# A DLRM feature-interaction tower: a ninth feature by one-hot lookup from the second wide tile on, a Gram buffer of one tile, two z buffers, three index slots

## The chip, the core and the metric

The kernel runs on one core of a Trainium2 chip. The metric is the device time of one execution in microseconds (us), median of several runs; lower is better.

## What is computed

For each of 2048 samples there are 27 features of 128 numbers: `r_bottom_output` (feature 0) and one row from each of 26 embedding tables. The 351 dot products of feature pairs, and feature 0 itself, go through three dense layers, all in float32:

```python
e = jnp.stack([tbl_0[ids[:, 0]], ..., tbl_25[ids[:, 25]]], axis=1)
all_emb = jnp.concatenate([bottom_output[:, None, :], embeddings], axis=1)
gram = jnp.einsum('bfd,bgd->bfg', all_emb, all_emb)
z = gram[:, _TRIU_I, _TRIU_J]                      # 351 per sample
h = jnp.concatenate([z, r_bottom_output], axis=1)  # 479
h = jnp.maximum(h @ W_top1 + b_top1, 0.0)          # 512
h = jnp.maximum(h @ W_top2 + b_top2, 0.0)          # 256
y = h @ W_top3
```

## The kernel before, in words

**Tiles.** A tile is 128 samples (16 of them), a pair is two tiles (8, numbered 0 to 7, `LAST` is 7), a wide tile is two pairs (4, index `q`). Tile `p` (0 or 1) of pair `i` is written (i, p).

**Two ways to fetch a row.** Eighteen features are gathered: GpSimd (POOL) issues one indirect DMA for each feature of each tile (line 317, 288 of them) into `rows[p]`, which holds one tile for either p. TensorE turns them group by group (`turn`, six groups of at most four features), and VectorE copies each group to `embT` (`place_group`; in the first pair ScalarE does). A group of (i, p) may be gathered only when the same group of (i-1, p) has been turned. The other eight features come from tables of 1000 rows that lie in SBUF as two parts, `parts`, a rounded value and the rest. For a wide tile, VectorE builds a one-hot matrix from the wide tile's indices (`build_onehot`, line 481), and TensorE multiplies it with the parts (`look_up`, line 347). One lookup is two halves; a half is four one-hot instructions and eight matmuls. There are three one-hot buffers (`BUILT`), so VectorE is at most three halves ahead. ScalarE takes each result out of PSUM (`stage_lookup`), then issues the load of the indices that will use the same slot of `ids_wide`, four lookups later (line 236).

**Gram, packing, dense layers.** `grams(i, p, h)` makes the dot products of half a tile in PSUM bank h. `move_gram` on ScalarE copies them to `gram`, which holds both tiles of a pair. Once both tiles are there, SyncE (SP) packs the upper triangle into `z` with nine DMAs (`pack`, line 283), and `mlp(i)` uses it.

**The order.** It is written by hand. I call stretch i what lies between the end of `mlp(i-2)` and the end of `mlp(i-1)`. On TensorE it is `look_up_phase(i)`: grams (i-1, 1), the halves of the stretch and the turns of (i, 0), mixed; then `mlp(i-1)`, with grams (i, 0) and the turns of (i, 1) mixed in. Odd stretches look up the set `SETS[0]` of wide tile (i+1)/2 (k = 0), even ones `SETS[1]` of wide tile i/2 (k = 1): four lookups, eight halves, in each of stretches 1 to 6. Stretch 7 (`look_up_phase(LAST)`) has none. VectorE builds the first three halves of a stretch during the dense layers of the stretch ahead, and five during the lookups. ScalarE's order in an odd stretch is: `move_gram` of (i-1, 1), two halves; `place_lookups`; `stage_lookup` of the first and second lookup; and so on. `stage_lookup` frees the PSUM bank that the lookup after the next needs. Before stretch 1 comes a start-up stretch in which the tables arrive, are split into parts, and wide tile 0 is looked up (lines 592 and 499); the raw tables land in `gram`, which is still free.

Of the kernel before, what the change touches and what calls it, by code (L numbers as in the profile page):

```python
# [18 lines left out]
SETS = ((12, 22, 19, 20), (8, 17, 26, 24))  # L19
LOOKED_UP = SETS[0] + SETS[1]  # L20
GATHERED = [f for f in range(1, F) if f not in LOOKED_UP]
# [15 lines left out]

GROUPS = evenly_spaced(GATHERED, GROUP)
NG = len(GROUPS)
NL = len(LOOKED_UP)  # L40
FIRST = [0, len(SETS[0]), NL]
# [17 lines left out]
WIDE_SLOTS = 4  # L59
BUILT = 3  # L60
assert NL % WIDE_SLOTS == 0
# [20 lines left out]
def tower(nc, bottomT, ids, ids_looked, tables, W1, b1, W2, b2, W3, out):  # L82
# [8 lines left out]
    NPAIRS = F * (F - 1) // 2  # L91
    V = tables[LOOKED_UP[0] - 1].shape[0]
# [4 lines left out]
    SMALL_SLOTS = F * PAIR // (VCHUNKS * P)  # L97
# [3 lines left out]
    with ExitStack() as ctx:  # L101
# [3 lines left out]
        def sem(name):  # L105
# [17 lines left out]
        gram = sb("gram", [P, F, PAIR])  # L123
        in_gram = gram[0:VROWS].rearrange("p f s -> p (f s)")[:, 0:SMALL_SLOTS * VCHUNKS * P].rearrange(
            "p (n c d) -> p n c d", n=SMALL_SLOTS, c=VCHUNKS)

        def small(n):
            return in_gram[:, n % SMALL_SLOTS]

        z = sb("z", [P, CHUNKS, PAIR])  # L130
# [76 lines left out]
        block = ctx.enter_context(nc.Block())

        def move_gram_half(engine, copy, moved, i, p, h, quads):

            engine.wait_ge(gram_done, HALVES * (2 * i + p) + h + 1)
            for c in quads:
                s = P * p + (h * NQUAD + c) * PER_QUAD
                ins = copy(gram[0:F, :, s:s + PER_QUAD],  # L214
                           gram_ps[h][QUAD * c:QUAD * c + F, :, :].rearrange("f s g -> f g s"))
            ins.then_inc(moved, 1)

        def place_group(engine, copy, i, p, g):

            features = GROUPS[g]  # L220
# [6 lines left out]
        def pack_last(engine, queue):  # L227

            engine.wait_ge(h1_done, M1 * LAST)
            engine.wait_ge(last_moved, 2 * HALVES)  # L230
            for f, g, row, n in LAST_PACKS[queue]:
                engine.dma_start(z[row:row + n, :, P:PAIR], gram[g:g + n, f:f + CHUNKS, P:PAIR]
                                 ).then_inc(last_packed[queue], 16)

        def load_wide(engine, q, n):
            engine.dma_start(ids_wide[:, n % WIDE_SLOTS, :, 0:RUN],
                             ids_looked[0:1, bass.ds(RUNS * RUN * (NL * q + n), RUNS * RUN)]
                             .to_broadcast([P, RUNS * RUN]).rearrange("p (r c) -> p r c", r=RUNS)
                             ).then_inc(wide_loaded[n % WIDE_SLOTS], 16)

        def load_small(engine, n):
            table = tables[LOOKED_UP[n] - 1].rearrange("(p c) d -> p c d", p=VROWS)
            for a, b in SMALL_LOADS:
                engine.dma_start(small(n)[a:b], table[a:b]).then_inc(small_loaded[n], 16)

        @block.sync
        def _(sp):
# [5 lines left out]
            for n in range(1, WIDE_SLOTS):  # L253
                load_wide(sp, 0, n)
# [4 lines left out]
            for n in range(SMALL_BY_ACT + WIDE_SLOTS - 1, SMALL_SLOTS):  # L259
                load_small(sp, n)  # L260
# [3 lines left out]
            for n in range(SMALL_SLOTS, NL):  # L264
                sp.wait_ge(low_cast, n - SMALL_SLOTS + 1)
# [10 lines left out]
            def pack(j, moved, at=0, width=PAIR, b=None, first=False):  # L276
                if not first:
                    sp.wait_ge(h1_done, M1 * j)
                    if b is not None:
                        load_bottom(j + 1, b)  # L280
                sp.wait_ge(gram_moved, HALVES * moved)
                for f, g, row, n in TRIPLES:
                    sp.dma_start(z[row:row + n, :, at:at + width],  # L283
                                 gram[g:g + n, f:f + CHUNKS, at:at + width]).then_inc(z_packed, 16)

            pack(0, 2, first=True)
            for q in range(2, NWIDE):
                for k in range(2):
                    j = 2 * q - 3 + k
                    pack(j, 2 * j + 2, b=k)  # L290
            for j in range(LAST - 2, LAST):
                pack(j, 2 * j + 2, b=(j + 1) % 2)
            pack(LAST, TILES - 1, 0, P)
# [3 lines left out]
        def _(pool):  # L297
# [11 lines left out]
            def gather(i, p, slot, first=False):  # L309
                if first:  # L310
                    pool.wait_ge(first_ids_loaded[p], 16)
                for g, features in enumerate(GROUPS):
# [3 lines left out]
                    for f in features:  # L316
                        pool.indirect_dma_start(  # L317
                            rows[p][:, GATHERED.index(f), :], None, tables[f - 1],
# [3 lines left out]
            for p in range(2):  # L322
                gather(0, p, p, True)
            for p in range(2):
                gather(1, p, 2 + p)
            with pool.Fori(1, NPAIR_TILES // 2) as d:
                for e in range(2):
                    for p in range(2):
                        i = 2 * d + e
                        pool.wait_ge(ids_staged, 2 * i + p - SLOTS + 1)  # L330
                        pool.sem_inc(group_begun, 1)
                        gather(i, p, 2 * e + p)
# [3 lines left out]
        def _(pe):  # L336

            def look_up(q, n, half, first=False):
                if first and half == 0:
                    pe.wait_ge(low_cast, n + 1)  # L340
                pe.wait_ge(onehot_built, 2 * (NL * q + n) + half + 1)
                if half == 0 and not (first and n < 2):

                    pe.wait_ge(looked_staged, NL * q + n - (1 if n > 0 else 0))
                for c in range(HALF_CHUNKS):
                    for part in range(PARTS):
                        mm = pe.matmul(looked_ps[n % 2][:], parts[0:VROWS, n, part, HALF_CHUNKS * half + c, :],  # L347
# [369 lines left out]
```

## Time and profile before

| | |
|---|---|
| median of 3 runs | 391.16 us (390.1 to 392.31) |
| the profiled execution: time | 391.14 us |
| its span in the trace | 389.3 us |
| its mean granted TensorE clock | 0.956 of full speed |
| busy: TensorE (PE) / VectorE (DVE) / ScalarE (ACT) / GpSimd (POOL) | 320.3 / 231.8 / 148.0 / 277.9 us |

Times inside the trace count from the span's start. A row of the timeline names the engine, the line of the code, the tile written and the tiles read; a note in brackets gives the idle time just before and what ended it. A name that ends in q (SPq, ACTq) is the engine's issuing of DMAs.

### The profile page before, as it was taken

The page shows a single profiled execution, that of the slowest core. Times are in us where ns is not written, and L with a number is a line of the kernel's source. Part 1 is how long each engine was busy: PE and PEld are TensorE (multiplying, and loading weights), DVE is VectorE, ACT ScalarE, POOL GpSimd, SP SyncE. Part 2 cuts the span into 40 slices and gives each one's busy share as a digit, 9 for nine tenths or more (in the row PEclk, how much of TensorE's full clock was granted, in tenths as well). Part 3 has the DMA queues.
Part 4 walks back from the last instruction along what each step waited for, and adds up shares of the span by engine and source line. Part 5 has one row for each costly group of instructions (what it writes and reads, how often), then busy time and mean ns, then how long its engine had stood idle before and what let it go on. Part 6 is the DMA issues. An engine that isn't in the chain of part 4 may idle for free.

```text
span 389.3 us, 12426 instructions
## 1 busy us (share of the span) xinstructions
PE 320.3 (82%) x5364; PEld 252.1 (65%) x5364; DVE 231.8 (60%) x379; ACT 148.0 (38%) x274; POOL 277.9 (71%) x299
## 2 busy tenths in 40 slices
PE   0687777697999899899999899969995998158977
PEld 0555555575878677677878687757774776147776
DVE  4899999097557946394949584963758312121240
ACT  1334433281515352452435253704443253503322
POOL 7777777777777777777777777777777777777310
PEclk9999999899999999899999999989999899757999
DMA  6999645225323532254224522443224422222210
GB/s 165 239 249 241 156 91 138 73 70 157 84 69 86 138 87 69 56 138 116 71 56 114 128 70 68 107 106 95 67 60 136 103 67 70 72 74 56 55 20 5
DMA packets 32536, 39.15 MB, mean 101 GB/s; under 512 B 9466, under 2 KB 25505, under 8 KB 32484
## 3 DMA queue, kind: packets, MB, share of 16 engines
q0 software_dynamic: 9312, 18.94, 18.9%
q10 hardware_dynamic: 14632, 10.30, 11.3%
q1 hardware_dynamic: 8540, 9.14, 9.5%
q8 instruction: 42, 0.69, 0.7%
q14 instruction: 10, 0.08, 0.1%
HBM read 35.25 MB, written 0.01 MB: 91 GB/s over the span
## 4 chain that ended last, share of the span: by engine, by line
PE 39%; POOL 18%; DVE 17%; issue 11%; DMA 8%; SPq 3%; ACT 1%; POOLq 0%; ACTq 0%; DVEq 0%
POOL rows L317 18%; DVE onehot L481 14%; PE mlp_ps L403 11%; PE gram_ps L373 9%; PE looked_ps L347 8%; PE mlp_ps L431 5%; PE turned L359 4%; DMA z<-gram 3%; SPq L283 3%; DMA rows<-tbl,ids_now 3%; DVE parts L499 2%; DMA gram<-tbl 2%; PE mlp_ps L439 1%; DVE embT L224 1%; ACT gram L214 1%
## 5 line engine op out<-in xcount | busy, mean ns | idle before, releaser
L317 POOL DMA_INDIRECT rows<-tbl,ids_now x288 | 273.9, 951 | 88.1 <-issue 86.3
L481 DVE TENSOR_SCALAR onehot<-ids_wide,row_number 128x513 fp32r<-128x513 int32 x256 | 172.0, 736 | 3.8 <-DMA ids_wide<-ids_looked 3.8
L347 PE MATMUL looked_ps<-onehot,parts 125*128 125x512 f32 x512 | 142.5, 424 | 29.1 <-DVE parts L499 18.6
L347 PEld LDWEIGHTS looked_ps<-onehot,parts 125*128 125x128 f32 x512 | 97.0, 199 | 57.1 <-DVE onehot L481 16.0
L224 DVE COPY embT<-turned 128x512 f32<-128x512 f32 (+2 forms) x84 | 49.2, 590 | 133.8 <-PE turned L359 133.8
L214 ACT COPY gram<-gram_ps 27x432 f32<-27x432 f32 x124 | 63.4, 511 | 66.8 <-PE gram_ps L373 59.1
L373 PE MATMUL gram_ps<-embT 128*27 128x27 f32 x4096 | 55.5, 196 | 16.4 <-issue 12.1
L373 PEld LDWEIGHTS gram_ps<-embT 128*27 128x27 f32 x4096 | 46.3, 106 | 31.8 <-issue 27.0
L359 PE MATMUL turned<-identity,rows 128*128 128x128 f32 x288 | 49.7, 286 | 20.2 <-DMA rows<-tbl,ids_now 19.8
L359 PEld LDWEIGHTS turned<-identity,rows 128*128 128x128 f32 x288 | 35.9, 145 | 32.3 <-DMA rows<-tbl,ids_now 22.8
L403 PE MATMUL mlp_ps<-z,w 126*128 126x256 f32 (+1 forms) x204 | 47.6, 371 | 0.5 <-DMA z<-gram 0.5
L403 PEld LDWEIGHTS mlp_ps<-z,w 126*128 126x128 f32 x204 | 35.1, 194 | 5.0 <-issue 0.7
L431 PE MATMUL mlp_ps<-h,w 128*128 128x256 f32 (+1 forms) x144 | 30.5, 357 | 0.0
L623 ACT ACTIVATE h<-mlp_ps,bias 128x256 f32<-128x256 f32 (+1 forms) x30 | 14.0, 468 | 37.6 <-PE mlp_ps L403 37.3
L574 ACT COPY embT<-looked_ps 128x256 f32<-128x256 f32 x16 | 10.8, 676 | 44.6 <-PE looked_ps L347 44.5
L431 PEld LDWEIGHTS mlp_ps<-h,w 128*128 128x128 f32 x144 | 24.0, 190 | 2.2
L572 ACT COPY staged<-looked_ps 128x512 f32<-128x512 f32 x16 | 9.3, 587 | 41.9 <-PE looked_ps L347 41.8
L586 ACT COPY embT<-staged 128x512 f32<-128x512 f32 (+2 forms) x24 | 22.7, 1059 | 0.0
L403 PE MATMUL mlp_ps<-bottom,w 128*128 128x256 f32 (+1 forms) x68 | 19.3, 365 | 0.7 <-issue 0.4
L631 ACT ACTIVATE h<-mlp_ps,bias 128x256 f32<-128x256 f32 (+1 forms) x16 | 7.4, 461 | 23.3 <-PE mlp_ps L431 23.3
L403 PEld LDWEIGHTS mlp_ps<-bottom,w 128*128 128x128 f32 x68 | 12.7, 195 | 2.2 <-ACT y L636 0.6
L592 ACT CAST parts<-gram 125x1024 fp32r<-125x1024 f32 x8 | 8.3, 1055 | 8.7 <-DMA gram<-tbl 8.6
(27 smaller groups left out, 57.6 us busy)
## 6 DMA issues: line engine op xcount, KB each, us to landing
ids_wide<-ids_looked ACTq DMA_DIRECT2D x33, 256.5 KB, 5.9
rows<-tbl,ids_now POOLq DMA_INDIRECT x288
gram<-tbl SPq DMA_DIRECT2D x6, 448.0 KB
bottom<-bottomT SPq DMA_DIRECT2D x8, 128.0 KB, 2.4
gram<-tbl ACTq DMA_DIRECT2D x2, 448.0 KB
ids_wide<-ids_looked SPq DMA_DIRECT2D x3, 256.5 KB, 12.8
z<-gram SPq DMA_DIRECT2D x7, 78.0 KB
w<-W ACTq DMA_DIRECT2D x1, 512.0 KB
```

The source lines that it names most:

```text
L214: ins = copy(gram[0:F, :, s:s + PER_QUAD], gram_ps[h][QUAD * c:QUAD * c + F, :, :].rearrange("f s g -> f g s"))
L224: copy(embT[:, P * p:P * p + P, features[0]:features[-1] + 1:step], turned[(NG * p + g) % 2][:, 0:n, :].rearrange("p f s -> p s f")).then_ ...
L283: sp.dma_start(z[row:row + n, :, at:at + width], gram[g:g + n, f:f + CHUNKS, at:at + width]).then_inc(z_packed, 16)
L317: pool.indirect_dma_start(rows[p][:, GATHERED.index(f), :], None, tables[f - 1], bass.IndirectOffsetOnAxis(ap=ids_now[:, slot, f - 1:f], a ...
L347: mm = pe.matmul(looked_ps[n % 2][:], parts[0:VROWS, n, part, HALF_CHUNKS * half + c, :], onehot[built(q, n, half) % BUILT][0:VROWS, c, 0: ...
L359: mm = pe.transpose(turned[b][:, k, :], rows[p][:, GATHERED.index(f), :], identity[:])
L373: mm = pe.matmul(gram_ps[h][QUAD * c:QUAD * c + F, q, :], e, e, start=True, stop=True)
L403: return pe.matmul(to[:, 0:width], w1[0:n, k, P * m:P * m + P], x_of(k, n), start=start, stop=stop)
L431: mm = pe.matmul(mlp_ps[m % 2][:, 0:width], w2[:, k, P * m:P * m + P], h1[:, k, 0:width], start=(k == 0), stop=(k == M1 - 1))
L481: ins = dve.tensor_scalar(onehot[h % BUILT][:, c, :], ids_wide[:, n % WIDE_SLOTS, :, 0:RUN], row_number[:, k:k + 1], None, ALU.is_equal)
L586: place = act.copy(embT[:, :, features[0]:features[-1] + 1:step], staged[k][:, n:n + len(features), at:at + PAIR].rearrange("p n s -> p s n"))
L623: act.activation(h1[:, m, 0:width], (last_ps[m] if last else mlp_ps[m % 2])[:, 0:width], ACT.Relu, bias=bias1[:, m:m + 1]).then_inc(h1_rea ...
```

## The change

- Feature 2 joins `SETS[0]` as its fifth member from wide tile 1 on (stretches 1, 3 and 5). In wide tile 0 (the first four tiles) it is gathered as before. So the last 12 tiles gather 17 features in place of 18. The groups stay six in number, but their sizes go from 4, 3, 3, 4, 2, 2 to 2, 4, 3, 4, 2, 2.
- Its table is a ninth one to load and split; it comes last.
- `gram` holds one tile. The pack of a pair becomes two packs of nine DMAs, one for each tile, each of half the bytes, into one of two z buffers. `move_gram` of a tile waits until the pack of the tile ahead of it has landed (`z_packed`).
- `ids_wide` has three slots: the load that ScalarE issues behind a lookup is for the third lookup after it.
- Raw tables land in `gram`, the second half of `embT` and `h1`, still six at a time.

```diff
-SETS = ((12, 22, 19, 20), (8, 17, 26, 24))
+SETS = ((12, 22, 19, 20, 2), (8, 17, 26, 24))
+EXTRA_FROM = 1
+def looked_up_in(q):
+    return [n for n in range(NL) if n != EXTRA or q >= EXTRA_FROM]
-WIDE_SLOTS = 4
+WIDE_SLOTS = 3
...
-        gram = sb("gram", [P, F, PAIR])
-        z = sb("z", [P, CHUNKS, PAIR])
+        gram = sb("gram", [P, F, P])
+        z = [sb(f"z{b}", [P, 2, CHUNKS, P]) for b in range(2)]
...
+            def pack(j, p):
+                if j >= 2:
+                    sp.wait_ge(h1_done, M1 * (j - 1))
+                sp.wait_ge(gram_moved, HALVES * (2 * j + p + 1))
+                for f, g, row, n in TRIPLES:
+                    sp.dma_start(z[j % 2][row:row + n, p], gram[g:g + n, f:f + CHUNKS, :]).then_inc(z_packed, 16)
+            for j in range(NPAIR_TILES):
+                pack(j, 0)
+                if 1 <= j < LAST:
                     sp.wait_ge(h1_done, M1 * j)
+                    load_bottom(j + 1, (j + 1) % 2)
+                if j < LAST:
+                    pack(j, 1)
...
-                    pe.wait_ge(looked_staged, NL * q + n - (1 if n > 0 else 0))
+                if half == 0 and number >= 2:
+                    pe.wait_ge(looked_staged, number - 1)
...
+            for t in range(NL0, NL):
+                cast_low(t)
...
-                if load is not None:
-                    load_wide(act, load, (n + WIDE_SLOTS) % NL)
+                if number + WIDE_SLOTS < len(LOOKUPS):
+                    load_wide(act, *LOOKUPS[number + WIDE_SLOTS])
...
             def move_gram(i, p, h, first=False):
-                if p == 0 and h == 0 and not first:
-                    act.wait_ge(z_packed, PACKED * i)
+                if h == 0 and not first:
+                    act.wait_ge(z_packed, PACKED * (2 * i + p))
```

Line numbers of the new kernel differ by 34 to 53 from the old ones. On VectorE, here is the lookup phase of stretch 3 before (`onehot` rows are halves, `embT<-turned` rows are placed groups):

```order
L224 COPY embT<-turned 128x128x4
L481 TENSOR_SCALAR onehot<-ids_wide,row_number 128x513 x4
L224 COPY embT<-turned 128x128x2
L481 TENSOR_SCALAR onehot<-ids_wide,row_number 128x513 x4
L224 COPY embT<-turned 128x128x2
L489 COPY embT<-bottom 128x256
```

And the same place in the new kernel:

```order
L263 COPY embT<-turned 128x128x4
L523 TENSOR_SCALAR onehot<-ids_wide,row_number 128x513 x4
L263 COPY embT<-turned 128x128x2
L523 TENSOR_SCALAR onehot<-ids_wide,row_number 128x513 x4
L263 COPY embT<-turned 128x128x2
L523 TENSOR_SCALAR onehot<-ids_wide,row_number 128x513 x8
L531 COPY embT<-bottom 128x256
```

Two halves more (the `x8` row) stand at the end of the phase. TensorE, at the same place, before:

```order
L347 MATMUL looked_ps<-onehot,parts 128x512 x8
L359 MATMUL turned<-identity,rows 128x128 x2
L347 MATMUL looked_ps<-onehot,parts 128x512 x16
L403 MATMUL mlp_ps<-z,w 128x256 x3
L403 MATMUL mlp_ps<-bottom,w 128x256
```

and in the new kernel:

```order
L386 MATMUL looked_ps<-onehot,parts 128x512 x8
L398 MATMUL turned<-identity,rows 128x128 x2
L386 MATMUL looked_ps<-onehot,parts 128x512 x32
L444 MATMUL mlp_ps<-z,w 128x256 x3
L444 MATMUL mlp_ps<-bottom,w 128x256
```

The 16 added matmuls stand behind the last turn of the phase and ahead of the dense layers. On ScalarE, the head of stretch 3 before (`embT<-staged` is `place_lookups`):

```order
L214 COPY gram<-gram_ps 27x27x16 x8
L586 COPY embT<-staged 128x256x2 x2
L572 COPY staged<-looked_ps 128x512
L236 DMA ids_wide<-ids_looked 128x3x171
L572 COPY staged<-looked_ps 128x512
```

and in the new kernel:

```order
L253 COPY gram<-gram_ps 27x27x16 x8
L636 COPY embT<-staged 128x256x2 x2
L636 COPY embT<-staged 128x256
L620 COPY staged<-looked_ps 128x512
L276 DMA ids_wide<-ids_looked 128x3x171
L620 COPY staged<-looked_ps 128x512
```

One more copy to `embT` stands ahead of the first staging, and with it ahead of the index load.

## Rows read from the trace of the kernel before

**Rows 1.** The page: busy time, share of the span, instructions, of three engines.
```profile
PE 320.3 (82%) x5364; PEld 252.1 (65%) x5364; DVE 231.8 (60%) x379; ACT 148.0 (38%) x274; POOL 277.9 (71%) x299
```

**Rows 2.** Timeline of POOL: start, duration, line; the first and last of 288 gathers.
```profile
3.48 1.18 POOL L317 DMA_INDIRECT rows<-tbl,ids_now  x1 [0.58 <-issue]
...
363.95 0.95 POOL L317 DMA_INDIRECT rows<-tbl,ids_now  x1 [0.30 <-issue]
```

**Rows 3.** Waits of the whole span: us in total, times, longest.
```profile
POOL rows L317 <- PE turned L359: 1.5, 5, 0.3
```

**Rows 4.** Timelines of ACT, PE, DVE and SP in stretch 1.
```profile
72.56 2.08 ACT L214 COPY gram<-gram_ps 27x432 f32<-27x432 f32 x4 [4.83 <-PE gram_ps L373]
...
83.28 1.78 ACT L586 COPY embT<-staged 128x512 f32<-128x512 f32 x2
85.10 0.59 ACT L572 COPY staged<-looked_ps 128x512 f32<-128x512 f32 x1
...
85.83 2.11 PE L347 MATMUL looked_ps<-onehot,parts 125*128 125x512 f32 x8
...
88.35 2.70 DVE L481 TENSOR_SCALAR onehot<-ids_wide,row_number 128x513 fp32r<-128x513 int32 x4
...
83.40 6.83 SPq L283 DMA_DIRECT2D z<-gram  x9
...
96.51 1.53 PE L403 MATMUL mlp_ps<-z,w 126*128 126x256 f32 x6 [0.28 <-DMA z<-gram]
```

**Rows 5.** Landing of packs: the view of tile z; the chain that ended last, stretch 1.
```profile
DMA to landing us min/median/max: 3.0/3.0/4.1
...
89.59 6.79 DMA z<-gram
```

**Rows 6.** Landing of index loads, view of tile ids_wide: whole span; 160 to 180 us.
```profile
DMA to landing us min/median/max: 4.0/6.3/12.8
...
DMA to landing us min/median/max: 5.5/5.5/5.5
```

**Rows 7.** Timelines of ACT, DVE and PE in stretch 3.
```profile
167.06 0.39 ACTq L236 DMA_DIRECT2D ids_wide<-ids_looked  x1
...
172.10 2.70 DVE L481 TENSOR_SCALAR onehot<-ids_wide,row_number 128x513 fp32r<-128x513 int32 x4
...
177.86 2.13 PE L347 MATMUL looked_ps<-onehot,parts 125*128 125x512 f32 x8 [0.87 <-DVE onehot L481]
```

**Rows 8.** Groups of instructions, shapes apart: count, busy us, mean ns, idle before.
```profile
L586 ACT COPY embT<-staged 128x256 f32<-128x256 f32 x4 | 2.9, 730 | 0.0
```

**Rows 9.** Timelines of ACT, DVE and PE around stretches 5 and 6.
```profile
228.36 2.08 ACT L214 COPY gram<-gram_ps 27x432 f32<-27x432 f32 x4 [1.23 <-PE gram_ps L373]
...
239.56 2.09 ACT L214 COPY gram<-gram_ps 27x432 f32<-27x432 f32 x4 [1.60 <-PE gram_ps L373]
...
247.29 0.38 ACTq L236 DMA_DIRECT2D ids_wide<-ids_looked  x1
...
252.65 2.70 DVE L481 TENSOR_SCALAR onehot<-ids_wide,row_number 128x513 fp32r<-128x513 int32 x4
...
256.12 0.44 PE L359 MATMUL turned<-identity,rows 128*128 128x128 f32 x2 [3.93 <-DMA rows<-tbl,ids_now]
...
294.80 0.66 PE L359 MATMUL turned<-identity,rows 128*128 128x128 f32 x4 [0.94 <-DMA rows<-tbl,ids_now]
...
300.41 0.44 PE L359 MATMUL turned<-identity,rows 128*128 128x128 f32 x2 [3.10 <-DMA rows<-tbl,ids_now]
```

**Rows 10.** Timelines of PE and ACT in stretch 7.
```profile
326.06 2.07 PE L373 MATMUL gram_ps<-embT 128*27 128x27 f32 x128
...
332.16 2.08 ACT L214 COPY gram<-gram_ps 27x432 f32<-27x432 f32 x4 [1.58 <-PE gram_ps L373]
...
352.71 2.93 PE L403 MATMUL mlp_ps<-z,w 126*128 126x256 f32 x6
...
367.44 0.44 PE L359 MATMUL turned<-identity,rows 128*128 128x128 f32 x2 [0.85 <-DMA rows<-tbl,ids_now]
```

More of the change, by code:

```diff
@@ L16 @@
 F = NUM_TABLES + 1
-SETS = ((12, 22, 19, 20), (8, 17, 26, 24))
+SETS = ((12, 22, 19, 20, 2), (8, 17, 26, 24))
 LOOKED_UP = SETS[0] + SETS[1]
-GATHERED = [f for f in range(1, F) if f not in LOOKED_UP]
+EXTRA_FROM = 1
+EXTRA = len(SETS[0]) - 1
+GATHERED = [f for f in range(1, F) if f not in LOOKED_UP or f == LOOKED_UP[EXTRA]]
+ROW = {f: n for n, f in enumerate(GATHERED)}
 GROUP = 4
@@ L35, in evenly_spaced, with groups_of, gathers_until @@
     return runs
-GROUPS = evenly_spaced(GATHERED, GROUP)
-NG = len(GROUPS)
+GROUPS_WITH = evenly_spaced(GATHERED, GROUP)
+GROUPS_WITHOUT = evenly_spaced([f for f in GATHERED if f != LOOKED_UP[EXTRA]], GROUP)
+NG = len(GROUPS_WITH)
+assert len(GROUPS_WITHOUT) == NG
 NL = len(LOOKED_UP)
+def groups_of(i):
+    return GROUPS_WITH if i < 2 * EXTRA_FROM else GROUPS_WITHOUT
+def gathers_until(i, g):
+    return sum(len(groups_of(j)[g]) for j in range(i + 1))
+def looked_up_in(q):
+    return [n for n in range(NL) if n != EXTRA or q >= EXTRA_FROM]
+TABLE_ORDER = looked_up_in(0) + ([EXTRA] if EXTRA_FROM > 0 else [])
 FIRST = [0, len(SETS[0]), NL]
@@ L91, in tower @@
     NPAIRS = F * (F - 1) // 2
+    LOOKUPS = [(q, n) for q in range(NWIDE) for n in looked_up_in(q)]
+    NUMBER = {x: s for s, x in enumerate(LOOKUPS)}
+    NL0 = len(looked_up_in(0))
     V = tables[LOOKED_UP[0] - 1].shape[0]
@@ L263, in _ @@
                 load_bottom(b, b)
-            for n in range(SMALL_SLOTS, NL):
-                sp.wait_ge(low_cast, n - SMALL_SLOTS + 1)
+            for n in range(LANDINGS, NL):
+                sp.wait_ge(low_cast, n - LANDINGS + 1)
                 load_small(sp, n)
@@ L322, in _ @@
             for p in range(2):
-                gather(0, p, p, True)
+                gather(0, p, p, groups_of(0), True)
             for p in range(2):
[L325 to L332, printed above, removed]
+                gather(1, p, 2 + p, groups_of(1))
+            for first, end in ((1, EXTRA_FROM), (EXTRA_FROM, NPAIR_TILES // 2)):
+                if first < end:
+                    with pool.Fori(first, end) as d:
+                        for e in range(2):
+                            for p in range(2):
+                                i = 2 * d + e
+                                pool.wait_ge(ids_staged, 2 * i + p - SLOTS + 1)
+                                pool.sem_inc(group_begun, 1)
+                                gather(i, p, 2 * e + p, groups_of(2 * first))
             pack_last(pool, "pool")
@@ L378, in look_up_phase @@
             def look_up_phase(i, q=None, k=None, first=False):
-                halves = halves_of(k) if q is not None else []
+                halves = halves_of(q, k) if q is not None else []
                 if first:
@@ L392, in look_up_phase, with mlp @@
                         turn(i, 0, m)
-            def mlp(j, b, width=PAIR, at=0, grams_of=None, turn_of=None, first=False, last=False):
+            def mlp(j, b, width=PAIR, tile=None, grams_of=None, turn_of=None, first=False, last=False):
                 def x_of(k, n):
-                    return z[0:n, k, at:at + width] if k < CHUNKS else bottom[b][:, at:at + width]
+                    tiles = slice(0, 2) if tile is None else slice(tile, tile + 1)
+                    return z[b][0:n, tiles, k, :] if k < CHUNKS else bottom[b][:].rearrange(
+                        "d (t s) -> d t s", t=2)[:, tiles, :]
                 def first_layer(m, k, start, stop):
@@ L464, in _ @@
             mlp(LAST, 1, P, 0)
-            mlp(LAST + 1, 1, P, P, last=True)
+            mlp(LAST + 1, 1, P, 1, last=True)
         @block.vector
@@ L519, in turn_of_pair @@
                         stage_ids(2 * i + 2 + p, 2 * (1 - b) + p)
-                halves = halves_of(k) if q is not None else []
+                halves = halves_of(q, k) if q is not None else []
                 if (q, k) == (1, 0):
@@ L563, in _, with stage_lookup @@
         def _(act):
-            def stage_lookup(q, n, first=False, load=None):
+            def stage_lookup(q, n, first=False):
+                number = NUMBER[q, n]
+                bank = looked_ps[number % 2]
                 k = SET_OF[n]
```

185 lines of the change are left out of this document (94 added, 91 removed).

## The prediction

> **What bounds the kernel now.** I read the page's busy times first [rows 1]. No engine is full: TensorE 82%, POOL 71%. The share hides that POOL never rests: the timeline of POOL shows the first gather at 3.48 us and the last of 288 at 363.95, one every (363.95 - 3.48) / 287 = 1.26 us (1.25 in the steady part; each is 0.95 busy and 0.30 of issue) [rows 2], and all its waiting for TensorE's turns is 1.5 us [rows 3]. So POOL is a wall: nothing that needs the last rows can start before 365. But TensorE is nearly a second wall. Up to stretch 5 it follows its own order, and its first wait for rows is at 252 to 256; from there the waits are 3.93, 0.94 and 3.10 us [rows 9], then most of stretch 7, where `mlp(6)` starts 352.71 - 326.06 = 26.65 us after the stretch does [rows 10].
>
> How much room has TensorE? Take the gathers' waits out. Stretch 5 gives back 3.9 and stretch 6 4.0. In stretch 7 the next thing late is the pack of (6, 1): its Gram is moved at 332.16 + 2.08 = 334.2, nine issues take 6.8 [rows 4], and a pack lands 3.0 after its last issue when little else is moving [rows 5], so 344.0, or 18.0 after the stretch's start in place of 26.65: 8.6 back. The last turn gives 0.85 [rows 10]. Together 17.4 us. TensorE's own chain would end at 389.3 - 17.4 = 371.9. The change is good only if it lengthens that chain by less than 17.4.
>
> **What the change takes off.** Twelve gathers of 1.25 us: POOL's last one would end at 364.9 - 15.0 = 349.9, if TensorE frees `rows` in time. Twelve transposes of 0.1 us and the shorter copies of the first group go with them: I take 0.5 us off the chain in all.
>
> **What it adds to the chain.** (a) *Two halves in each of stretches 3 and 5.* The end of the lookup phase goes at VectorE's pace: TensorE's last half at 177.86 had waited 0.87 for the one-hot [rows 7]. Four one-hots take 2.70 [rows 7], and what follows them starts 0.08 ahead of their end: 2.62. TensorE's eight matmuls take only 2.1, but the halves stand at the end of VectorE's phase, with nothing to hide behind. So 2 x 2.62 = 5.2 us each time.
>
> (b) *Three index slots.* The load for the fourth lookup of the stretch now goes out behind the staging of its first, on ScalarE. In stretch 3 ScalarE issues there at 167.06 [rows 7]; the new copy of feature 2 ahead of it costs 0.7 [rows 8], so 167.8. In this stretch a load landed after 5.5, over the run after 4.0 to 12.8 with a median of 6.3 [rows 6]. I take 5.5: 173.3. VectorE wants those indices at 172.10 [rows 7]: 1.2 late, and that delay goes down the same one-hot chain. In stretch 5: issue at 247.29, plus 0.7, plus 0.7 for the next point, plus 5.5 is 254.2, wanted at 252.65 [rows 9]: 1.5 late. In even stretches ScalarE issues earlier against VectorE, and I count nothing; without that cover each late us would be a us on the chain, in three stretches.
>
> (c) *One Gram tile.* ScalarE may move (i-1, 1) only when the pack of (i-1, 0) has landed. That pack has nine DMAs of half the bytes, but issue does not shrink with bytes (the nine, of 78 down to 6 KB, took 6.83 [rows 4]), so it takes 6.8 + 3.0 = 9.8 from the move. In stretch 5: moved 228.36 + 2.08 = 230.4, landed 240.3, ScalarE wants it at 239.56 [rows 9]: 0.7, as used above. In stretches 2, 3, 4 and 6 the same sum comes out just in time.
>
> *Stretch 1 is the dear one*, since Gram (0, 0) and (0, 1) follow each other closely there. (0, 0) is moved at 72.56 + 2.08 = 74.6. SP has nothing else left then: 74.7 + 6.8 + 3.0 = 84.5. Only now may ScalarE move (0, 1), two copies of 2.05, then the placing of 1.78: staging of the first lookup at 90.4, where it was at 85.10 [rows 4]. Behind ScalarE queue two things. TensorE's fifth half needs the bank that this staging frees; it started at 85.83, right behind it. And the fourth lookup's indices: 90.4 + 5.5 = 95.9, while VectorE began that half at 88.35 [rows 4]. From 95.9 it builds four halves (two old, two new) with two copies between, 4 x 2.62 + 0.9 = 11.4, so 107.3, and the last eight matmuls end at 109.5. `mlp(0)` began at 96.51. So **stretch 1 grows by 13.0 us**, of which 5.2 are the added halves.
>
> *A rule weighed.* Rows 5 show 3.0 us as the shortest time from a pack's issue to its landing, and 6.8 on the chain when index loads run beside it. The Trainium skill, DMA: Bandwidth & Descriptors, section on the anatomy of one DMA, puts a fixed part of about 2.0 us on a DMA and next to nothing for so few bytes; it is a fit for the GpSimd path. By it the first pack would land 1 us sooner, and the estimate of the time would be 398 in place of 399.
>
> **Hidden at no cost.** The ninth table's load, cast and split: its split is one VectorE instruction of 1.2 us behind the last one-hot of the start-up, where VectorE then waits for turns that come long after. Were it not hidden, it would be 1.2 us. The nine more pack issues of each pair: SP waits most of the time. At the end, moving (7, 1) waits for the pack of (7, 0): moved 8.4 after `mlp(6)` starts, landed at 18.2, wanted at about 17.8; the second bank comes later and covers the 0.4.
>
> **Does POOL stay out of it?** On the new schedule the turns of (6, 1) end about 341, the gathers of (7, 1) about 355 with landing 358, and TensorE wants them from 365 on. POOL stalls a few us here and there, and no longer ends the run.
>
> **Sum.** Against the profiled span of 389.3: + 13.0 (stretch 1) + 5.2 + 1.2 (stretch 3) + 5.2 + 1.5 (stretch 5) - 0.5 - 17.4 = + 8.2, so a span of 397.5. The execution's own time is 1.84 over its span, and equals the median of the runs (391.14 against 391.16). Prediction: **399 us**, 2% slower.
>
> **The bounds.** Low: loads land in 4.0 (1.5 less in each of the three stretches, but for stretches 3 and 5 only until they are in time: 1.2 and 1.5), and the first pack 1 us sooner: 5.2 less, so 394. Some 3 us more if ScalarE's part in stretch 1 overlaps better than I have it. High: loads take 7.5 (as one group of them did about 85 us) and the packs of first tiles land in 6.8 in place of 3.0 (3.8 on ScalarE in stretches 1, 3 and 5): 2.0 x 3 + 3.8 x 3 = 17, an upper end of 416 if all came at once; half of it gives 407.
>
> **Rivals.**
> 1. *Gathers stay the measure, and the lookups slip into TensorE's gaps* (faster). If VectorE and ScalarE kept ahead, only matmuls would be added, 3 x 4.2 = 12.6, under the room of 17.4: a span of 384.5, so 386. For it: POOL is the only engine without a gap, and gets 15 us back. Against it: [rows 7] show TensorE waiting for VectorE exactly where the halves are added. It decides where the whole growth is under 17.
> 2. *Stretch 1 is milder* (no change). If the pack of (0, 0) and the index load are both hidden, stretch 1 grows by 5.2 and the sum is + 0.4: 391.5.
> 3. *Packs collide with index loads in every stretch* (slower still, above 407): [rows 5] have the 6.79 that speaks for it; against it, packs of first tiles go out during dense layers, when no index load is running.
>
> Chances: my forecast 68%, rival 1 12%, rival 2 13%, rival 3 7%. About 0.5% (2 us) is what a measurement of this kernel can tell from no change; so faster 12%, same 13%, slower 75%. The range from 391 to 407 holds the forecast with its bounds and most of rival 2, and leaves out rivals 1 and 3.
>
> **What would show it.** In the new profile: `mlp(0)` begins near 109 and not 96; ScalarE's first Gram copy of (0, 1) near 84.5, released by a z DMA; VectorE waits for `ids_wide` in stretches 1, 3 and 5; stretches 3 and 5 are about 6 us longer without the waits for rows; POOL has gaps and ends its gathers near 355; in stretch 7 TensorE waits for the z pack and not for rows. I am wrong if POOL's gathers still run without a gap to 350 and the end follows them by 24 us.

## The result: 1.5% slower, by a ratio of 1.015

| | before | changed |
|---|---|---|
| median of 4 runs, us | 391.62 | 397.09 |
| lowest to highest, us | 390.1 to 392.31 | 395.55 to 398.26 |
| ratio (95% interval) | | 1.015 (1.0121 to 1.0179) |
| profiled execution, its span, us | 391.14, 389.3 | 395.55, 393.7 |

The same kernel measured once more (`e9`) gave 397.41 us (394.59 to 399.67) and a ratio of 1.0217 (1.0165 to 1.0268). The prediction was 399, range 391 to 407. The profiled execution is the shortest of the four: it shows + 4.4 us of span, where the medians show + 5.5 and, in `e9`, + 7.8. An execution more than 1.5% above the shortest one of its kernel is left out of all medians and ratios here, and the profiled executions of `e6`, `e7` and `e10` are of that kind.

### The profile after

First the page: busy time, share of the span and instructions; the engines' shares of the chain that ended last; and two groups of instructions with their mean length and idle time.

```profile
PE 329.9 (84%) x5400; PEld 258.3 (66%) x5400; DVE 247.6 (63%) x404; ACT 153.9 (39%) x284; POOL 266.6 (68%) x287
...
PE 51%; DVE 26%; issue 8%; DMA 8%; ACT 5%; SPq 1%; ACTq 0%; DVEq 0%
...
L353 POOL DMA_INDIRECT rows<-tbl,ids_now x276 | 263.0, 953 | 88.5 <-issue 77.0
L523 DVE TENSOR_SCALAR onehot<-ids_wide,row_number 128x513 fp32r<-128x513 int32 x280 | 188.0, 737 | 6.0 <-DMA ids_wide<-ids_looked 6.0
```

Against [rows 1], POOL has 11.3 us less to do and VectorE 15.8 more. The second line matters most: POOL is not in the chain that ended last at all. The waits of the whole span say what took its place (us in total, times, longest):

```profile
PE gram_ps L412 <- issue: 13.8, 17, 2.7
POOL rows L353 <- PE turned L398: 11.1, 24, 1.8
...
ACT gram L253 <- DMA z<-gram: 8.0, 1, 8.0
DVE onehot L523 <- DMA ids_wide<-ids_looked: 6.0, 4, 3.7
```

In [rows 3] POOL waited 1.5 us for TensorE; now it waits 11.1, because TensorE frees the row buffers too late for it, and no wait of TensorE for rows is left. The timeline of POOL ends its gathers at 354.3, where [rows 2] had 364.9:

```profile
353.36 0.94 POOL L353 DMA_INDIRECT rows<-tbl,ids_now  x1 [0.30 <-issue]
```

**Where the time went.** I cut both traces at the last layer's matmuls of each dense layer. The seven stretches and the tail after them changed by + 9.2, + 0.9, + 6.7, - 0.3, + 4.1, - 5.5, - 9.7 and - 1.1 us: together + 4.4. So the lookups and the new layout made stretches 1, 3 and 5 longer by 20.0, and the waits for rows that are gone from stretches 6, 7 and the tail gave back 16.3.

**Stretch 1.** These are timelines of ACT, DVE and PE after (start, duration, line, tile, idle before and its releaser).

```profile
82.03 4.18 ACT L253 COPY gram<-gram_ps 27x432 f32<-27x432 f32 x8 [7.95 <-DMA z<-gram]
...
87.92 0.59 ACT L620 COPY staged<-looked_ps 128x512 f32<-128x512 f32 x1
...
80.40 0.69 DVE L263 COPY embT<-turned 128x512 f32<-128x512 f32 x1 [10.53 <-PE turned L398]
...
84.78 0.56 DVE L263 COPY embT<-turned 128x384 f32<-128x384 f32 x1 [1.07 <-PE turned L398]
...
92.08 2.71 DVE L523 TENSOR_SCALAR onehot<-ids_wide,row_number 128x513 fp32r<-128x513 int32 x4 [0.45 <-DMA ids_wide<-ids_looked]
...
98.09 5.31 DVE L523 TENSOR_SCALAR onehot<-ids_wide,row_number 128x513 fp32r<-128x513 int32 x8
...
105.43 0.81 PE L444 MATMUL mlp_ps<-z,w 126*128 126x256 f32 x3
```

And two pieces of the chain that ended last, the landings in it:

```profile
80.25 1.76 DMA z<-gram
...
87.92 4.13 DMA ids_wide<-ids_looked
```

The new waits are all there, and smaller than forecast: ScalarE stands 7.95 us for the pack, and VectorE's fourth lookup begins at 92.08 where [rows 4] had 88.35. But it waited only 0.45 us for its indices. It was already at 91.63 for another reason: its copies of turned rows came late, at 80.40, and then it waited 1.07 more. In this trace the cause is on TensorE, whose Gram of (0, 1) ran in pieces. The timelines of PE, first of before (its second half), then after (pieces of both halves):

```profile
78.18 0.40 PE L373 MATMUL gram_ps<-embT 128*27 128x27 f32 x26
79.35 1.57 PE L373 MATMUL gram_ps<-embT 128*27 128x27 f32 x102 [0.77 <-issue]
```

```profile
76.38 0.41 PE L412 MATMUL gram_ps<-embT 128*27 128x27 f32 x23 [0.31 <-issue]
...
81.60 2.31 PE L412 MATMUL gram_ps<-embT 128*27 128x27 f32 x93 [0.38 <-issue]
```

Before, it ended at 80.9; now at 83.9. That is a step that the prediction does not have. In the second trace of the same kernel (`e9`) it does not set the pace; the experiments come back to it.

**Stretches 3 and 7.** Timelines of DVE and PE:

```profile
183.78 2.71 DVE L523 TENSOR_SCALAR onehot<-ids_wide,row_number 128x513 fp32r<-128x513 int32 x4 [1.42 <-DMA ids_wide<-ids_looked]
...
189.79 5.30 DVE L523 TENSOR_SCALAR onehot<-ids_wide,row_number 128x513 fp32r<-128x513 int32 x8
...
192.53 2.14 PE L386 MATMUL looked_ps<-onehot,parts 125*128 125x512 f32 x8 [0.84 <-DVE onehot L523]
195.15 2.14 PE L386 MATMUL looked_ps<-onehot,parts 125*128 125x512 f32 x8 [0.48 <-DVE onehot L523]
...
353.63 2.33 PE L412 MATMUL gram_ps<-embT 128*27 128x27 f32 x151 [3.34 <-ACT embT L636]
357.97 1.46 PE L412 MATMUL gram_ps<-embT 128*27 128x27 f32 x105 [2.01 <-issue]
359.36 2.07 PE L444 MATMUL mlp_ps<-z,w 126*128 126x256 f32 x4
```

In stretch 3, VectorE waits 1.42 for indices and then builds the two added halves in 5.30, with TensorE waiting in front of each half at the end of the phase. In stretch 7, `mlp(6)` starts at 359.36, 18.15 us after the first matmul of the stretch at 341.21; [rows 10] gave 26.65.

### The profile page after: what moved, and what is told of

Read it like the earlier page. It is cut to its first block, busy times and chain, and to the rows that moved or that the text cites. A ratio compares the mean times of both kernels' runs of the same rounds, so it can differ in the third digit from the quotient of the medians.

```text
span 393.7 us, 12618 instructions
## 1 busy us (share of the span) xinstructions
PE 329.9 (84%) x5400; PEld 258.3 (66%) x5400; DVE 247.6 (63%) x404; ACT 153.9 (39%) x284; POOL 266.6 (68%) x287
## 3 DMA queue, kind: packets, MB, share of 16 engines
q10 hardware_dynamic: 14548, 10.30, 11.4%
## 4 chain that ended last, share of the span: by engine, by line
PE 51%; DVE 26%; issue 8%; DMA 8%; ACT 5%; SPq 1%; ACTq 0%; DVEq 0%
DVE onehot L523 22%; PE mlp_ps L444 14%; PE gram_ps L412 13%; PE looked_ps L386 10%; PE mlp_ps L472 7%; DMA ids_wide<-ids_looked 5%; PE turned L398 5%; ACT gram L253 2%; DMA gram<-tbl 2%; ACT embT L636 2%; DVE embT L263 2%; PE mlp_ps L480 2%; DVE parts L542 2%; SPq L321 1%; PE looked_ps L444 0%
## 5 line engine op out<-in xcount | busy, mean ns | idle before, releaser
L353 POOL DMA_INDIRECT rows<-tbl,ids_now x276 | 263.0, 953 | 88.5 <-issue 77.0
L523 DVE TENSOR_SCALAR onehot<-ids_wide,row_number 128x513 fp32r<-128x513 int32 x280 | 188.0, 737 | 6.0 <-DMA ids_wide<-ids_looked 6.0
L386 PE MATMUL looked_ps<-onehot,parts 125*128 125x512 f32 x560 | 153.9, 418 | 39.6 <-DVE parts L542 19.3
L386 PEld LDWEIGHTS looked_ps<-onehot,parts 125*128 125x128 f32 x560 | 103.9, 196 | 73.5 <-DVE onehot L523 27.6
L263 DVE COPY embT<-turned 128x256 f32<-128x256 f32 (+2 forms) x84 | 48.5, 585 | 121.1 <-PE turned L398 120.4
L412 PE MATMUL gram_ps<-embT 128*27 128x27 f32 x4096 | 56.9, 197 | 20.4 <-issue 13.8
L398 PE MATMUL turned<-identity,rows 128*128 128x128 f32 x276 | 46.9, 281 | 1.3 <-DVE embT L263 1.2
L398 PEld LDWEIGHTS turned<-identity,rows 128*128 128x128 f32 x276 | 34.4, 142 | 11.0 <-issue 2.5
L620 ACT COPY staged<-looked_ps 128x512 f32<-128x512 f32 x19 | 11.1, 586 | 54.7 <-PE looked_ps L386 54.6
L636 ACT COPY embT<-staged 128x512 f32<-128x512 f32 (+2 forms) x30 | 26.1, 992 | 0.0
L271 POOL DMA_DIRECT2D z<-gram x3 | 1.6, 533 | 26.2 <-DVE gram L253 26.2
```

What stands on the lines that cost most here:

```text
L263: copy(embT[:, P * p:P * p + P, features[0]:features[-1] + 1:step], turned[(NG * p + g) % 2][:, 0:n, :].rearrange("p f s -> p s f")).then_ ...
L353: pool.indirect_dma_start(rows[p][:, ROW[f], :], None, tables[f - 1], bass.IndirectOffsetOnAxis(ap=ids_now[:, slot, f - 1:f], axis=0),).th ...
L386: mm = pe.matmul(looked_ps[number % 2][:], parts[0:VROWS, n, part, HALF_CHUNKS * half + c, :], onehot[built(q, n, half) % BUILT][0:VROWS, ...
L398: mm = pe.transpose(turned[b][:, k, :], rows[p][:, ROW[f], :], identity[:])
L412: mm = pe.matmul(gram_ps[h][QUAD * c:QUAD * c + F, q, :], e, e, start=True, stop=True)
L523: ins = dve.tensor_scalar(onehot[h % BUILT][:, c, :], ids_wide[:, number % WIDE_SLOTS, :, 0:RUN], row_number[:, k:k + 1], None, ALU.is_equal)
```

## The experiments

Theory A is the prediction's: TensorE and VectorE have 17.4 us of room behind the gathers, and the added halves cost it at VectorE's pace. The rivals: TensorE's added matmuls are the cost, or the new layout (three index slots, one Gram tile) is, or the saved gathers give back less than they should. Two later runs ask what slowed the Gram. The edits of `e1` to `e4`, `e10` are of one or two constants, and I show them together:

```diff
-EXTRA_FROM = 1
+EXTRA_FROM = 4      # e1: no ninth lookup, new layout;  e2: 2;  e3, e10: 3
-WIDE_SLOTS = 3
+WIDE_SLOTS = 4      # e4 and e10
```

| run | gathers | us | ratio to before (95%) | profiled span |
|---|---|---|---|---|
| e1_layout_only | 288 | 391.04 | 1.0023 (0.9992 to 1.0053) | 389.5 |
| e2_from_wide2 | 280 | 392.25 | 1.0052 (1.0026 to 1.0078) | 389.4 |
| e3_from_wide3 | 284 | 386.76 | 0.9911 (0.9891 to 0.9932) | 386.5 |
| e4_four_slots | 276 | 396.65 | 1.0184 (1.015 to 1.0218) | 392.5 |
| e5_few_matmuls | 276 | 400.21 | 1.0183 (1.0133 to 1.0234) | 398.3 |
| e6_few_onehots | 276 | 392.19 | 0.9993 (0.9963 to 1.0024) | 392.1 |
| e7_before_276 | 276 | 377.09 | 0.9646 (0.9578 to 0.9714) | 381.0 |
| e8_before_228 | 228 | 371.28 | 0.9443 (0.9413 to 0.9473) | 370.9 |
| e9_new_again | 276 | 397.41 | 1.0217 (1.0165 to 1.0268) | 392.8 |
| e10_wide3_four_slots | 284 | 385.56 | 0.9874 (0.9845 to 0.9903) | 390.2 |
| e11_before_early_pack | 288 | 390.04, one run | none | 388.2 |
| e12_layout_late_pack | 288 | 390.69, one run | none | 388.9 |

**How much room was there?** `e7` and `e8` are the kernel before with fewer gathers and nothing added, so TensorE turns old rows in place of the skipped ones; in `e8` even POOL has time to spare.

```diff
+SKIPPED = {2}                      # e7;  e8: {2, 6, 10, 14, 18}
                     for f in features:
+                        if skip and f in SKIPPED:
+                            continue
...
```

> The kernel before, but feature 2 is not gathered in the last 12 tiles (its old rows are turned again): 276 gathers, nothing added. My theory (the gathers are a wall, and TensorE's chain would end at 371.9): 389.3 - 15.0 = 374.3 of span, 376 us. Rival (TensorE has less room than I read off its waits): above 380.

> The kernel before, but five features are not gathered in the last 12 tiles (old rows are turned): 228 gathers, and POOL has 75 us less to issue, so it can no longer be the wall. It measures the length of TensorE's own chain in the kernel before: I worked out 371.9 of span, 373.7 us. Rival (the chain is as long as 380 or more, and the room was an artefact of my sum): 382 or more.

`e8` ended after 370.9 us of span, where the working of the prediction had TensorE's own chain at 371.9. Its waits:

```profile
POOL rows L320 <- PE turned L362: 34.0, 26, 6.4
...
PE gram_ps L376 <- issue: 14.4, 10, 3.5
```

POOL waits for TensorE for 34.0 us and TensorE never for rows, so this is the floor of the rest of the kernel: 18.4 us under 389.3. That it lies so near the 17.4 worked out is partly luck. `mlp(6)` ends 22.4 us earlier than before (346.4 for 368.8), where the sum gives 16.5, and the tail behind it is 4.0 longer, where the sum has it 0.85 shorter. `e7` got 13.9 us by the ratio (14.9 by the medians) of the 15.0 that twelve gathers last: the removal alone pays nearly in full. What the change lost, it lost on what it adds.

**The lookups wide tile by wide tile.**

> The new layout with no ninth lookup at all: feature 2 is gathered in all 16 tiles (288 gathers), while Gram keeps one tile, z two buffers, ids_wide three slots, and the ninth table is still loaded and split. My theory (the gathers were the wall before, and the layout costs only TensorE's chain, which has 17 us of room there): 391.5 us, within 1 us of the kernel before. Rival (one Gram tile or three slots cost the end by themselves, since moving a tile waits for a pack): 394 to 397, with the last gather again near 364.

> Feature 2 is looked up only from wide tile 2 on, so in stretches 3 and 5: 280 gathers, eight fewer than before. My theory (each stretch with a fifth lookup puts 5 to 6 us on TensorE's chain, and that chain is what ends last): stretch 1 falls back by 5 to 6 us, so 391 us against 397 of the new kernel. Rival (the growth of stretch 1 comes from the one Gram tile and not from the lookup): 395 to 397.

> Feature 2 is looked up only in wide tile 3, so in stretch 5 alone: 284 gathers, four fewer than before. My theory: TensorE's chain is then about 382 us of span, under the wall of the gathers, which stands at 389.3 - 4 x 1.25 = 384.3; time 386 us, faster than the kernel before by 1.3%. Rival (the ninth lookup gives nothing back, since the wall of the gathers is not what ended the kernel before): 391 or more.

The layout alone costs nothing in the total. In its trace stretch 1 still ends 5.3 us later (117.92 against 112.64), and the gathers, the last at 363.33, hide it. The ratios then go down with the first wide tile that has the ninth lookup and up with each further one: 1.0023, 0.9911, 1.0052, 1.015. That curve is theory A's. Worked out from the ratios and some 390 us, four gathers fewer shorten the run by 4.4 us of their 5.0, as long as POOL is the wall. The next four cost 5.5 us, and the last four another 3.8 or 6.4, by the two measurements of the changed kernel, since TensorE's chain is the wall by then.

**VectorE or TensorE?** One run leaves out six of eight matmuls of a half of feature 2, the other three of four one-hots.

```diff
-                for c in range(HALF_CHUNKS):
+                for c in ([0, HALF_CHUNKS - 1][half:half + 1] if n == EXTRA else range(HALF_CHUNKS)):      # e5, matmuls
-                for c in range(HALF_CHUNKS):
+                for c in range(HALF_CHUNKS - 1 if n == EXTRA else 0, HALF_CHUNKS):                         # e6, one-hots
```

> The new kernel, but each half of feature 2's lookup has 2 matmuls in place of 8 (the others are left out); its one-hots are all built. My theory (the added halves stand at VectorE's pace): only the last half of each of the three stretches gets shorter, 1.6 us each, so 397 - 5 = 392 us. Rival (TensorE's own 48 matmuls are what the lookup costs): 36 of them at 0.26 gone, 9.5 us, 387.5.

> The new kernel, but each half of feature 2's lookup builds 1 one-hot in place of 4 (the others are left out, the buffer keeps what it had); all its matmuls run. My theory: TensorE goes through the two added halves without a wait, 0.9 and 0.5 us saved in each of three stretches, 4 us in all: 393. Rival (VectorE is not on the path): 397. Other rival (the one-hots are the whole cost of 5.2 a stretch): 386 or less.

`e6` is back at the level of before, 1.5 to 2.2% under the changed kernel, by the two measurements of that: VectorE's pace is on the path, as theory A had it. That is 6 to 9 us, where theory A had 4, and far from the other rival's 386; its size was not taken apart. Its timeline of PE in stretch 3 has the last three halves in one piece, where the changed kernel waits in front of each:

```profile
187.84 5.86 PE L386 MATMUL looked_ps<-onehot,parts 125*128 125x512 f32 x24 [0.85 <-DVE onehot L523]
```

`e5` missed under both theories, which had it faster: it is no faster at all. In its trace stretches 3 and 5 last 50.2 and 46.5 us, against 50.1 and 47.5. Two things hide what the left-out matmuls gave. The first stands in stretch 3; here are the timeline and the window of PE in `e5` (a window has us, PE busy, granted clock, DMA share, GB/s), and then the same of the changed kernel:

```profile
196.89 0.73 PE L386 MATMUL looked_ps<-onehot,parts 125*128 125x512 f32 x2 [1.87 <-DVE onehot L523]
197.46 2.51 PE L444 MATMUL mlp_ps<-z,w 126*128 126x256 f32 x6
...
197.00:200.00 3.00, 3.00 (x9) 0.62 0.41 96
```

```profile
197.13 1.46 PE L444 MATMUL mlp_ps<-z,w 126*128 126x256 f32 x6
...
197.00:200.00 3.00, 2.91 (x96) 1.00 0.44 96
```

VectorE's last one-hot ends at 196.83 in `e5` and at 195.09 in the changed kernel. The dense layers begin 0.63 us behind it, and not 2.04: 1.4 us saved, near the 1.6 that theory A had for the last half. The first of the two added halves gives nothing, since TensorE waits 1.87 us for one-hots instead; the rival's 3.2 us a stretch are not there. But TensorE had been busy for only 1.27 of the 4 us from 193 to 197 (3.52 in the changed kernel), and then its granted clock fell: the first six matmuls of the dense layers take 2.51 us for 1.46. That takes the 1.4 back. The same piece takes 2.72 us in stretch 1 and 2.76 in stretch 5.

The second is the tail, which is 5.3 us longer. The timeline of PE there, and two windows:

```profile
376.98 1.41 PE L412 MATMUL gram_ps<-embT 128*27 128x27 f32 x127 [2.21 <-issue]
380.63 0.41 PE L412 MATMUL gram_ps<-embT 128*27 128x27 f32 x16 [2.25 <-issue]
380.97 1.65 PE L444 MATMUL mlp_ps<-z,w 126*128 126x128 f32 x6
```

```profile
377.00:381.00 4.00, 1.75 (x144) 0.70 0.01 4
381.00:385.00 4.00, 4.00 (x22) 0.50 0.10 23
```

The Gram of (7, 1) stood twice for 2.2 us with nothing to wait for that the profile shows. Behind that the granted clock was 0.50, which is 1.2 GHz, and six matmuls took 1.65 us, where the changed kernel has them in 0.94 at 1.00, which is 2.4 GHz. This is not a mark of the left-out matmuls. The traces of `e7`, `e8` and `e10` have the same tail, here `e8`:

```profile
353.29 0.40 PE L376 MATMUL gram_ps<-embT 128*27 128x27 f32 x14 [2.24 <-issue]
353.62 1.65 PE L406 MATMUL mlp_ps<-z,w 126*128 126x128 f32 x6
```

From the end of `mlp(6)` to the end of `mlp(7)`'s first tile these four take 15.8 to 16.0 us, and the ten traces with one gap there take 10.7 to 12.8. What brings the second gap was not tried.

**The index slots.**

> The new kernel with four index slots in place of three; all else the same. My theory: VectorE's waits for ids_wide behind the start (2.3 us of 6.0) go, and with them 2 to 2.5 us of the time: 395 us against 397. Rival (the index loads were hidden, what is seen as their wait is only passed on): no change, 397.

> The new kernel once more, unchanged, as the measure for e10 and, through the kernel before, for the four slots of e4 (ratio 1.018 there). If four slots give what the traces say (1.2 us of span between the new kernel and e4), the ratio to the kernel before is 1.020 here; if the first measurement (1.015) comes back, e4's slots gave nothing in time.

With four slots VectorE's wait for indices falls to the 3.3 us of the start-up (6.0 and 8.7 in the two traces of the changed kernel), and the ends of stretches 1, 3 and 5 come 1.1 to 1.4 us sooner in the trace. In the time, 1.0184 against 1.0217 and 1.015 cannot be told apart. `e9`, the unchanged new kernel, shows why: its executions lie 5.1 us apart.

**What slowed stretch 1.** Two runs move the first pack alone. `e11` is the kernel before, with two Gram tiles and no wait for a pack, but its first pack goes out tile by tile, beside the Gram of (0, 1). `e12` is `e1` with the first pack held until that Gram is done.

```diff
-            pack(0, 2, first=True)
+            pack(0, 1, 0, P, first=True)       # e11
+            pack(0, 2, P, P, first=True)
...
+                if j == 0 and p == 0:          # e12
+                    sp.wait_ge(gram_done, 2 * HALVES)
```

> The kernel before, with one thing of the new one: the first pair is packed in two packs, tile by tile, so nine DMAs run on SP while TensorE makes the Gram of (0, 1); nobody waits for them early. My theory (those DMAs slow the feeding of TensorE's 128 small matmuls, and the thinner work lets its clock fall): Gram (0, 1) ends 1.5 to 3 us later than at 80.9, the granted clock between 80 and 85 us is under 1, mlp(0) starts 1 to 3 us later than 96.5. Rival (the clock falls for another reason of the new layout): 80.9 and clock 1.00 as before.

> The layout-only kernel e1, but the first pack also waits until both halves of Gram (0, 1) are made (about 81 us). My theory: TensorE goes through Gram (0, 1) as in the kernel before (done by 82, clock 1.00 from 80 to 85), while ScalarE's first move of (0, 1) comes 6 to 7 us later than at 83.3, near 90, and with it the staging and the index load: the end of stretch 1 moves from 117.9 to 121 or later. Rival (the pack has no part in it): Gram (0, 1) ends near 84 again.

The timelines of DVE and PE of `e11`:

```profile
79.54 0.69 DVE L224 COPY embT<-turned 128x512 f32<-128x512 f32 x1 [11.51 <-PE turned L360]
...
84.24 0.56 DVE L224 COPY embT<-turned 128x384 f32<-128x384 f32 x1 [1.39 <-PE turned L360]
...
91.02 2.70 DVE L482 TENSOR_SCALAR onehot<-ids_wide,row_number 128x513 fp32r<-128x513 int32 x4
...
79.10 0.89 PE L374 MATMUL gram_ps<-embT 128*27 128x27 f32 x47
80.20 2.66 PE L374 MATMUL gram_ps<-embT 128*27 128x27 f32 x81 [0.20 <-issue]
...
98.74 1.46 PE L404 MATMUL mlp_ps<-z,w 126*128 126x256 f32 x6
```

The timelines of ACT and PE of `e12`:

```profile
90.35 4.17 ACT L253 COPY gram<-gram_ps 27x432 f32<-27x432 f32 x8 [15.66 <-DMA z<-gram]
...
79.79 1.52 PE L414 MATMUL gram_ps<-embT 128*27 128x27 f32 x102 [1.15 <-issue]
```

With nine pack DMAs beside it, the last 81 matmuls of the Gram take 2.66 us, where before 102 took 1.57. VectorE's wait of 1.4 for the second group comes up as in the changed kernel, its fourth lookup starts at 91.02 for 88.35, and `mlp(0)` at 98.74 for 96.51. With the pack held back, 102 matmuls take 1.52 again and the Gram ends at 81.3. So in `e11` the early pack costs about 2.2 us through TensorE's Gram. Each of the two is one trace, but the others agree: from its first matmul to its last, Gram (0, 1) takes 5.3 to 5.4 us in the four traces without a pack beside it (before, `e7`, `e8`, `e12`), and 5.7 to 9.2 in the ten with one. Does the clock do it? The windows from 80 to 85 us, of before, after and `e11` (columns as above):

```profile
80.00:85.00 5.00, 4.94 (x77) 1.00 0.22 58
```

```profile
80.00:85.00 5.00, 4.21 (x133) 0.50 0.24 62
```

```profile
80.00:85.00 5.00, 4.32 (x91) 1.00 0.28 74
```

`e11` is slow at a granted clock of 1.00, so the clock is not needed for it. The changed kernel has both: pieces, and then a clock of 0.50 through 80 to 85 us. What the lower clock adds there, no run separates. `e12` shows the other cost alone, 15.66 us of ScalarE's wait, and `mlp(0)` at 108.22: a held pack is no way out.

In the changed kernel the two costs do not add up. The timelines of DVE and PE of `e9`, the same kernel once more:

```profile
92.82 2.71 DVE L523 TENSOR_SCALAR onehot<-ids_wide,row_number 128x513 fp32r<-128x513 int32 x4 [3.97 <-DMA ids_wide<-ids_looked]
...
80.21 0.87 PE L412 MATMUL gram_ps<-embT 128*27 128x27 f32 x23 [0.42 <-issue]
```

Here the Gram ended at 81.1, VectorE was ready at 88.85, and it waited 3.97 us for its indices: the fourth lookup began at 92.82, no sooner than the 92.08 with the late Gram. So what sets the end of stretch 1 is the chain of the prediction, pack, ScalarE, index load; the late Gram only takes the place of the wait.

**The best version** is `e10`, the ninth lookup in the last wide tile alone, with four slots.

> Feature 2 looked up in wide tile 3 only, and four index slots: the version that I would keep. My theory: the gathers (284) and TensorE's chain end about together in e3 (last gather 360.1, span 386.5), so four slots shorten only one of the two: 0 to 1 us less than e3, ratio to the kernel before 0.988 to 0.991. Rival (the slots' wait was on the path in full, 3.8 us of VectorE's waits): 0.982.

It is 1.3% faster than before and beats both kernels. Against `e3` (0.9911) the intervals overlap, so the fourth slot's own share is open. In the traces it is there: stretch 1 has the same work in both, and with four slots it has no wait for indices (2.33 us in `e3`) and ends 2.9 us sooner.

## Why the prediction held where it did, and where it missed

- **The wall moves from POOL to TensorE's chain, with 17.4 us of room: right, the size partly by luck.** `e8` gives 18.4, out of 22.4 up to `mlp(6)`, where 16.5 were forecast, and a tail that is longer and not shorter. POOL's gathers end at 354.3 for "near 355", with 11.1 us of waits.
- **Two added halves at VectorE's pace, 5.2 us a stretch: right.** Eight one-hots last 5.30 with TensorE waiting behind them, and `e6` takes three quarters of them off and is back at before. Stretch 3 grew by 6.7 (5.9 in `e9`), forecast 6.4.
- **Three slots: half right.** Stretch 3's wait was 1.42 for 1.2 forecast, and in `e9` there was none. Stretch 5's was none for 1.5: the load went out at 266.18 and VectorE wanted it at 271.20, as it had been held 2.01 us by a late turn. Stretch 5 without its waits for rows grew by 4.1 + 3.9 = 8.0, for 6.7; of that the lookups explain 5.2. The remaining 2.8 was not taken apart.
- **Stretch 1 grows by 13.0: the way was right, the size too large, at 9.2 (10.0 in `e9`).** This is the largest error. The term that was mis-sized is the pack's "6.8 + 3.0 = 9.8"; it took 7.9 us, 74.11 to 82.03, and 8.1 in `e9`. Two things are wrong in it. The trace counts a landing from the start of its issue (the ninth issue begins at 80.25, where the chain's piece of 1.76 does), so the last issue, 0.6 us, was in my sum twice. And the 3.0 of [rows 5] was read as that of a pack of SyncE, which it is not. The view of tile z, of POOL alone, shows whose it is:

```profile
L232 POOL DMA_DIRECT2D z<-gram x3: 582/597/675, 376.1 to 377.4; - x3
...
DMA to landing us min/median/max: 3.0/3.0/4.1
```

  These are the three DMAs that GpSimd issues for the very last tile, and the same view of SyncE alone has no landing at all. The 3.0 went into the room of 17.4 as well, in stretch 7. SyncE's ninth DMA took 1.76 us, and 1.89 in `e9`. The index load then took 4.1 and not 5.5 (4.7 in `e9`). The fourth lookup started at 92.08, for 95.9, and the 11.4 us from there to the last one-hot were 11.3. One assumption failed beside it: that TensorE's Gram of (0, 1) would run as before while nine DMAs go beside it. In the profiled execution it ended 3 us later and held VectorE to 91.63, so that indices in time would have left the lookup there. In `e9` it ended at 81.1 and the wait for indices was 3.97 us, as forecast in kind.
- **The layout's cover: right.** `e1` alone is within the measurement of before, and its 5.3 us in stretch 1 lie behind the gathers. Of the 9.2, the lookup itself then added 3.9 (4.7 in `e9`), for 5.2 forecast.
- **Stretch 7: right sum, by luck.** `mlp(6)` came 18.15 us into the stretch for 18.0 forecast. The step named the z pack as the thing next late. The rows show TensorE waiting 3.34 for ScalarE's placing, which now includes feature 2, and 2.01 with nothing to wait for that the profile shows. The pack was not late: its ninth issue began at 355.5, and with the 1.76 us of stretch 1 I estimate its landing at 357.3, 2 us ahead of `mlp(6)`. In `e8`, with rows early, `mlp(6)` came 16.61 us into the stretch.
- **The sum: too high by 3.8 in the profiled execution** (+ 4.4 for + 8.2 of span). By stretch, forecast and measured:

| stretch | 1 | 2 | 3 | 4 | 5 | 6 | 7 | tail | transposes |
|---|---|---|---|---|---|---|---|---|---|
| forecast, us | + 13.0 | 0 | + 6.4 | 0 | + 2.8 | - 4.0 | - 8.6 | - 0.9 | - 0.5 |
| measured, us | + 9.2 | + 0.9 | + 6.7 | - 0.3 | + 4.1 | - 5.5 | - 9.7 | - 1.1 | within the others |
| `e9`, us | + 10.0 | + 0.8 | + 5.9 | - 0.2 | + 4.7 | - 5.4 | - 11.4 | - 0.8 | within the others |

Stretch 1 makes the whole difference; the others miss by up to 1.5 each and cancel. In the medians the growth was 5.5 us and then 7.8, for the 8 forecast. That the medians lie nearer to it than the two traces (+ 4.4 and + 3.5 of span) is nothing that the sum foresaw: where the other executions of this kernel spend their time, no trace shows.

The rule that was weighed puts a fixed part of about 2.0 us on a small DMA (the Trainium skill, DMA: Bandwidth & Descriptors, the anatomy of one DMA). The chain's rows of SyncE's pack, 1.76 and 1.89 us, stand nearer to it than to the 3.0 that I took, though the rule is for DMAs of GpSimd, and GpSimd's own three took 3.0 to 4.1 before and 2.3 to 3.2 after. The 398 that it gave is nearer to the 397.09 measured, but this term is only 1 us of the 3.8 by which stretch 1 was too large.

The rivals: that gathers stay the measure is out (POOL has no share in the chain). That stretch 1 is milder was half true of its size, and not enough to make the run equal. That packs collide with index loads in every stretch is out: no wait for `z` after stretch 1.

## What to carry to other kernels

When work moves off the engine that is the wall, measure first where the next chain ends: the same kernel with still fewer of the wall's instructions and nothing added (`e8`) tells it in one run, to within what the tail varies (4 us here). Spend only that room: here one wide tile of the ninth lookup gains 0.9% (1.3% with four slots), two lose 0.5%, three lose 1.5 to 2.2%. Work added at the end of an engine's phase cost its whole length here, with nothing to hide behind. Halving a buffer moved transfers that ran late, behind idle engines, to a place beside other work, which they slowed. And look whose DMAs a view's landing times are of before they go into a sum.

## What the runs showed of the hardware

- **Runs of small matmuls have gaps.** The Grams, in halves of 128 matmuls of 128x27, had gaps in which nothing was waited for that the profile shows, up to 2.7 us long and 13.8 in all after (3.5 and 14.4 in `e8`). Nine DMAs beside one Gram made it end 2 us later (`e11`), at a full granted clock.
- **Fewer instructions were not a shorter run.** In `e5` TensorE idled where matmuls were left out, and the granted clock that fell took back the 1.4 us saved: six matmuls in 2.51 us for 1.46, in a window at 0.62 for 1.00.
- **A second gap in the last Gram costs 3 to 5 us.** In `e5`, `e7`, `e8` and `e10` two gaps of 2.0 to 2.6 us stand there, 127 matmuls apart in each of the four, with a granted clock of 0.50 behind them. That piece of the tail takes 15.8 to 16.0 us, for 10.7 to 12.8 in the other ten traces.
- **A pack's DMA on SyncE's queue, from one on-chip tile to another, landed 1.76 us after its issue began** in the chain of stretch 1 (1.89 in `e9`), where a full pack beside index loads took 6.79 ([rows 5]). Small packs took the same time to issue as large ones: nine in 6.78 us for half the bytes, for 6.83 in [rows 4].
